# Seven PSUM banks, clears on VectorE and a split placement ahead of a narrow attention's first turn

## The chip, the cores and the metric

The kernel runs on one core of a Trainium2 chip. The metric is the device time of one execution in microseconds (us). The core has five engines that run side by side and wait for each other on semaphores: TensorE (PE), VectorE (DVE), ScalarE (ACT), GpSimd (POOL) and SyncE (SP), which here only issues DMAs.

## The reference

The input is x, 8 sequences of 512 tokens of 128 features, in float32. Four stages follow, each with a residual sum:

```
x = x + norm(L0_attn(norm(x)))   # causal attention, 16 heads of 8 features
x = x + norm(L0_ffn(norm(x)))    # weights rounded to -1, 0, 1; gelu; norm
x = x + norm(L1_attn(norm(x)))   # causal attention, 16 heads of 64 features
x = x + norm(L1_ffn(norm(x)))    # full attention, 16 heads of 8 features, and 4 experts
```

The two attentions with heads of 8 features are what matters here. For each head: `scores = q @ k.T / sqrt(8)`, a softmax over the keys, and the product with v.

## The kernel before

`build` (the end of the program) runs five blocks one after the other: `narrow_attention` with the names "first" (causal), the rounded feed-forward block, the wide attention, `narrow_attention` with the names "last" (not causal), and the experts. All five engines meet between two blocks.

`narrow_attention` takes one sequence per turn, in 8 turns. The 16 heads lie in 4 groups of 4 heads. A head takes 32 of the 128 partitions: q and k are split into a high and a low bf16 part, so that one matmul gives a score nearly in float32; in two more rows stand the high and the low part of minus the row's maximum, so that the same matmul also subtracts the maximum. For that the queries of a head are set apart: in the tile `q_alone` (two buffers, for even and odd turns) each head has its 32 partitions filled and the other 96 at zero.

A turn does the scores, exponentials and products of its own sequence, and among these the front steps of the next one and the tail steps of the one before. The sequence of the first turn has nothing to hide behind: each engine's function `before` runs its front steps alone. In order (list `FRONT`, and then the rest of `before`):

- `norm` and `xn`: VectorE makes mean and variance (the last of it is var_eps, L115), POOL the power that gives rstd (L121), VectorE the normalised tokens xn (L128).
- `xt`: PE turns xn (L580), ScalarE copies it out of PSUM (L492). In "last", POOL also keeps a copy of xn (L338).
- `proj0` to `proj3`: for each 128 tokens PE multiplies with the weights of q, k and v (L583), and VectorE drains the result with the bias added (L383, L385).
- `high` (ScalarE, L497) and `low` (VectorE, L392): the bf16 parts.
- `parts0` to `parts3`: for each group PE turns the parts of q and k (8 transposes, L593) and VectorE copies the result into `qkt` (L397).
- `place`: SP copies the queries from `qkt` to `q_alone`, 4 DMAs of 128 KB, one for each head's place, all groups in each (L276).
- row blocks: 16 times (2 groups of 8) PE computes scores of 128 queries against all keys for two heads (L548, and the mask at L552), and VectorE takes minus their maximum (L361). Two pairs of PSUM banks (0 to 3) alternate. After block 7 and block 15 VectorE splits a group's maxima (`split_maxima`, L368, L369).
- `max0`: PE turns the split maxima of group 0 (L600), ScalarE copies them out (L502), and SP places them in `q_alone` with 4 DMAs (L282). Here PE does so behind all 16 row blocks.

All steps in the list that use PSUM on the way (`xt`, `proj`, `parts`, `max`, and in turns `out`, `attn`, `wo`) go through one bank, 6. The class `Stage` numbers them: `fill` lets PE wait until the step before has been read out of the bank, `drain` lets the reader wait until the step has been written, `after` lets any engine wait until it has been read.

`q_alone` must be clear before it is filled. POOL clears buffer 0 at the start of the block (L309, behind some smaller clears), VectorE buffer 1 behind `parts3` (L432).

On SP the order is: the DMAs of `place`, those of `max0`, a wait for buffer 1's clear, and in "first" `load_rest`: the loads of all weights of the later stages (L1770, some 30 DMAs). SP issues in order, so the DMAs of the first turn come behind these.

The first turn starts with PE's wait for `max0`'s DMAs. Then PE computes scores of group 0 (L638) in banks 4 and 5, ScalarE takes exponentials (L482), and row blocks 16 and up and the front steps of the next sequence are set among them. Before the scores of group 1 PE waits for the DMAs of `max1`, and so on.

Of the kernel before, what the change touches and what calls it, by code (L numbers as in the profile page):

```python
# [11 lines left out]
P = 128  # L12
# [52 lines left out]
class Stage:  # L65
# [3 lines left out]
    def __init__(self, written, read, names, base):  # L69
        self.written, self.read, self.names, self.base = written, read, names, base  # L70
# [62 lines left out]
class Narrow:  # L133
# [3 lines left out]
    def __init__(self, core, name, tag, causal, ctx):  # L137
# [49 lines left out]
        self.q_alone_ready = sig("q_alone_ready", 16 * GH)  # L187
        self.row_scores = sig("row_scores", GROUPS * TILES * 2)
# [40 lines left out]
    def stage(self, kind, t):  # L229
        count = lambda k: len(self.staged(k))  # L230
        if kind == "before":
            base = 0
        elif kind == "first":
            base = count("before")
        else:
            base = count("before") + count("first") + (t - 1) * count("mid")
            if kind == "after":
                base = base - count("mid") + count("last")
        return Stage(self.stage_written, self.stage_read, self.staged(kind), base)
# [13 lines left out]
def narrow_attention(core, name, tag, causal, w_qkv, b_qkv, w_o, b_o, weights, result):  # L253
# [6 lines left out]
    ST, STAGE, OUT = 4, 6, 7  # L260
    ROWS = GROUPS * TILES * 2

    with ExitStack() as ctx:
# [40 lines left out]
        def _(pool):  # L304
# [4 lines left out]
            nc.gpsimd.memset(s.q_alone[:, 0, :, :], 0.0).then_inc(s.cleared[0].sem, 1)  # L309
# [40 lines left out]
        def _(dve):  # L350
# [21 lines left out]
            def step(chain, stage, name, t, b):  # L372
# [7 lines left out]
                elif name[:4] == "proj":  # L380
                    c = int(name[4:])
                    stage.drain(dve, name)
                    nc.vector.tensor_tensor(s.qk[:, c, :, :].rearrange("p a d -> p (a d)"), PS[:, STAGE, 0:2 * D],  # L383
                                            b_qkv[:, 0:2 * D], ALU.add)
                    nc.vector.tensor_tensor(s.v[:, b, c, :, 0:HD8],  # L385
                                            PS[:, STAGE, 2 * D:3 * D].rearrange("p (h e) -> p h e", e=HD8),
# [8 lines left out]
                elif name[:5] == "parts":  # L395
                    stage.drain(dve, name)
                    nc.vector.tensor_copy(s.qkt[:, b, int(name[5:]), :, :].rearrange("p a t -> p (a t)"),  # L397
                                          PB[:, STAGE, :]).then_inc(s.stage_read.sem, 1)
                elif name[:3] == "out":
                    c = int(name[3:])  # L400
                    stage.drain(dve, name)
                    heads = PS[:, STAGE, :].rearrange("p (h r) -> p h r", r=QUAD)
# [4 lines left out]
                elif name == "wo":  # L407
                    stage.drain(dve, name)
                    nc.vector.tensor_tensor(s.y[:, :, :], PS[:, STAGE, :].rearrange("p (c d) -> p c d", d=D),
# [64 lines left out]
        def _(act):  # L474
# [14 lines left out]
            def step(stage, name, t):  # L489
                if name == "xt":  # L490
                    stage.drain(act, name)
                    nc.scalar.activation(s.xt[:, :], PS[:, STAGE, :], ACT.Copy).then_inc(s.stage_read.sem, 1)  # L492
# [7 lines left out]
                elif name[:3] == "max":  # L500
                    stage.drain(act, name)
                    nc.scalar.activation(s.max_t[:, int(name[3:]), :], PB[0:2 * GH, STAGE, 0:SEQ],  # L502
                                         ACT.Copy).then_inc(s.stage_read.sem, 1)
                elif name == "attn":
                    stage.drain(act, name)
                    nc.scalar.activation(s.attn_t[:, :], PS[:, STAGE, :], ACT.Copy).then_inc(s.stage_read.sem, 1)
# [26 lines left out]
        def _(pe):  # L533
# [4 lines left out]
            def row_scores(t, b, n, first):  # L538

                g, c, half = n // (2 * TILES), n // 2 % TILES, n % 2  # L540
                if n == 0:
                    pe.wait_ge(s.q_alone_ready.sem, s.q_alone_ready.at(t, 16 * GH))
# [30 lines left out]
            def step(stage, name, t, b):  # L573
# [3 lines left out]
                if name == "xt":  # L577
                    pe.wait_ge(s.xn_ready.sem, s.xn_ready.at(t, 1))
                    for c in range(TILES):
                        last = nc.tensor.transpose(PS[:, STAGE, c * P:(c + 1) * P], s.xn[:, b, c, :], ident[:, :])  # L580
                elif name[:4] == "proj":
                    c = int(name[4:])
                    last = nc.tensor.matmul(PS[:, STAGE, 0:3 * D], s.xt[:, c * P:(c + 1) * P], w_qkv[:, :],  # L583
                                            start=True, stop=True)
                elif name[:5] == "parts":
# [4 lines left out]
                    for a, parts in enumerate((s.q_parts, s.k_parts)):  # L590
                        for c in range(TILES):
                            at = a * SEQ + c * P
                            last = nc.tensor.transpose(  # L593
                                PB[:, STAGE, at:at + P],
                                parts[:, c, GH * g:GH * (g + 1), :].rearrange("p h r -> p (h r)"), ident_b[:, :])
                elif name[:3] == "max":
                    g = int(name[3:])
                    pe.wait_ge(s.max_ready.sem, s.max_ready.at(t, g + 1))
                    for c in range(TILES):
                        last = nc.tensor.transpose(PB[0:2 * GH, STAGE, c * P:(c + 1) * P],  # L600
                                                   s.max_parts[:, g, c, :, :].rearrange("p j r -> p (j r)"),
                                                   ident_b[:, :])
                elif name[:3] == "out":
# [3 lines left out]
                    for g in range(GROUPS):  # L607
                        last = nc.tensor.transpose(PS[:, STAGE, g * P:(g + 1) * P],
                                                   s.out_t[:, b, g, c * P:(c + 1) * P], ident[:, :])
                elif name == "attn":  # L610
                    for c in range(TILES):
                        last = nc.tensor.transpose(PS[:, STAGE, c * P:(c + 1) * P], s.attn[:, c, :], ident[:, :])
                elif name == "wo":
                    for c in range(TILES):
                        last = nc.tensor.matmul(PS[:, STAGE, c * P:(c + 1) * P], s.attn_t[:, c * P:(c + 1) * P],
# [538 lines left out]
class Wide:  # L1154
# [84 lines left out]
    def stage(self, kind, t):  # L1239
# [8 lines left out]
        return Stage(self.stage_written, self.stage_read, self.staged(kind), base)  # L1248
# [577 lines left out]
```

## Time and profile before

| what | us |
|---|---|
| median of 3 runs | 2453.18 |
| lowest and highest of them | 2445.12, 2454.64 |
| the profiled execution | 2449.31 |
| its span | 2447.6 |
| PE busy | 2010.2 (82% of the span) |
| VectorE busy | 1712.7 (70%) |
| ScalarE busy | 1052.0 (43%) |
| POOL busy | 667.7 (27%) |

The median is what counts. The span goes from the first to the last instruction of the profiled execution; all rows below are of that execution, and their times count from the start of the span. "First" takes the beginning of the span and "last" begins at 1624 us. A busy share is a mean over stages that differ.

### The profile page before, as it was taken

The numbers are of one execution on the slowest core, as the hardware profiler recorded it, in microseconds if no ns is written. First come the engines' busy times: TensorE is split into PE (matmuls) and PEld (weight loads), VectorE is DVE, ScalarE is ACT, GpSimd is POOL, SyncE is SP. The second block draws the span as 40 slices with busy tenths as digits, with TensorE's granted clock in tenths as the row PEclk, the third lists the DMA queues.
The fourth block names the chain that finished last, engine by engine and source line by source line (L and its number), as shares of the span: only waits on it lengthen the run. The fifth ranks groups of instructions, "written<-read, shape, count | busy, mean of one in ns | idle before, by whom it ended". The sixth has DMA issues, their size and how long they took to land. (4 is left out here: it accounts for less than half of the span.)

```text
span 2447.6 us, 42292 instructions
## 1 busy us (share of the span) xinstructions
PE 2010.2 (82%) x12666; PEld 1003.9 (41%) x12666; DVE 1712.7 (70%) x3955; ACT 1052.0 (43%) x1981; POOL 667.7 (27%) x1138
## 2 busy tenths in 40 slices
PE   3688878868478988888888889847999999979996
PEld 1344444435334444443444345322233333327774
DVE  4477677757547787776767676847888888844666
ACT  0454555534124343433343333403666666644442
POOL 1122222225415554544444445520000000000000
PEclk9899999978779999999999999957999999989998
DMA  2400000000022221222122212100000000000000
GB/s 52 107 11 11 11 11 10 11 1 1 3 63 66 53 66 49 55 52 61 50 58 52 60 48 62 40 0 9 10 10 10 9 9 9 10 1 5 9 9 13
DMA packets 91642, 72.06 MB, mean 29 GB/s; under 512 B 22112, under 2 KB 89312, under 8 KB 91488
## 3 DMA queue, kind: packets, MB, share of 16 engines
q1 hardware_dynamic: 91488, 70.25, 11.7%
q8 instruction: 66, 1.08, 0.2%
q14 instruction: 88, 0.72, 0.1%
HBM read 8.60 MB, written 2.10 MB: 4 GB/s over the span
## 5 line engine op out<-in xcount | busy, mean ns | idle before, releaser
L482 ACT ACTIVATE last_probs<-banks 128x512 f32<-128x512 f32 x512 | 282.4, 595 | 155.3 <-PE banks L638 153.2
L361 DVE TENSOR_REDUCE last_neg_max<-banks 128x2 f32<-128x1024 f32 x256 | 309.4, 1221 | 54.8 <-PE banks L548 50.8
L1543 ACT ACTIVATE wide_probs<-banks 128x512 f32<-128x512 f32 (+1 forms) x384 | 200.9, 524 | 341.1 <-PE banks L1643 339.5
L1392 DVE TENSOR_REDUCE wide_neg_max<-banks 128x1 f32<-128x128 f32 (+3 forms) x512 | 229.8, 470 | 84.9 <-PE banks L1565 73.2
L482 ACT ACTIVATE first_probs<-banks 128x512 f32<-128x512 f32 (+1 forms) x384 | 190.3, 523 | 193.5 <-PE banks L638 192.8
L361 DVE TENSOR_REDUCE first_neg_max<-banks 128x2 f32<-128x256 f32 (+3 forms) x256 | 204.1, 821 | 84.0 <-PE banks L552 82.2
L1407 DVE RECIPROCAL wide_inverse<-banks 128x128 f32<-128x128 f32 x256 | 241.4, 946 | 9.7 <-PE banks L1588 9.4
L1643 PE MATMUL banks<-wide_q,wide_k 128*128 128x512 bf16 (+3 forms) x1024 | 208.3, 307 | 7.5 <-DMA wide_q<-wide_max_t 6.1
L638 PE MATMUL banks<-last_q_alone,last_qkt 128*128 128x512 bf16 x512 | 175.5, 388 | 19.2 <-ACT last_probs L482 7.3
L1577 PE MATMUL banks<-wide_probs,wide_v 128*64 128x512 f32 (+3 forms) x1024 | 185.3, 462 | 3.2 <-POOL wide_probs L1367 3.2
L548 PE MATMUL banks<-last_qkt,last_q_alone 128*128 128x512 bf16 x512 | 158.1, 392 | 22.0 <-DVE last_neg_max L361 13.0
L1438 DVE TENSOR_TENSOR wide_part_low<-banks,wide_part_high 128x512 bf16<-128x512 f32 x128 | 88.2, 689 | 122.5 <-ACT wide_part_high L1515 111.6
L1643 PEld LDWEIGHTS banks<-wide_q,wide_k 128*128 128x128 bf16 x1024 | 80.7, 99 | 207.8 <-issue 91.8
L1563 PE MATMUL banks<-wide_k,wide_q 128*128 128x128 bf16 (+3 forms) x512 | 146.0, 307 | 23.7 <-DVE wide_neg_max L1392 23.5
L638 PE MATMUL banks<-first_q_alone,first_qkt 128*128 128x384 bf16 (+3 forms) x512 | 132.1, 316 | 33.2 <-DMA first_q_alone<-first_max_t 20.1
L1361 POOL TENSOR_TENSOR wide_pool_carrier<-minus_half 128x1 f32<-128x1 f32 x192 | 40.4, 210 | 421.9 <-ACT wide_probs L1543 416.3
L1124 PEld LDWEIGHTS banks<-w,experts_hidden 128*128 128x128 f32 x1024 | 131.9, 192 | 56.4 <-issue 50.2
L548 PE MATMUL banks<-first_qkt,first_q_alone 128*128 128x384 bf16 (+3 forms) x512 | 132.8, 314 | 24.0 <-DVE first_neg_max L361 17.1
L1602 PE MATMUL banks<-wide_xt,wide_wk 128*128 128x512 f32 x128 | 79.9, 709 | 86.6 <-DVE wide_part_low L1438 86.6
L1515 ACT ACTIVATE wide_part_high<-banks 128x512 bf16<-128x512 f32 x128 | 76.4, 597 | 172.7 <-PE banks L1602 172.7
L1099 ACT ACTIVATE experts_hidden<-banks,b 128x512 f32<-128x512 f32 x128 | 88.0, 688 | 133.0 <-PE banks L1117 133.0
L1124 PE MATMUL banks<-w,experts_hidden 128*128 128x128 f32 x1024 | 134.2, 275 | 0.5
(277 smaller groups left out, 3707.3 us busy)
## 6 DMA issues: line engine op xcount, KB each, us to landing
wide_q<-wide_part_high SPq DMA_DIRECT2D x128, 128.0 KB, 2.4
wide_k<-wide_part_high SPq DMA_DIRECT2D x256, 64.0 KB, 2.0
wide_q<-wide_part_low SPq DMA_DIRECT2D x128, 64.0 KB, 2.0
wide_k<-wide_part_low SPq DMA_DIRECT2D x128, 64.0 KB, 2.0
first_q_alone<-first_qkt SPq DMA_DIRECT2D x32, 128.0 KB, 2.6
last_q_alone<-last_qkt SPq DMA_DIRECT2D x32, 128.0 KB, 2.6
first_q_alone<-first_max_t SPq DMA_DIRECT2D x128, 2.0 KB
wide_q<-wide_max_t SPq DMA_DIRECT2D x128, 2.0 KB
```

Of the source, the lines that this page charges most:

```text
L361: nc.vector.tensor_reduce(s.neg_max[:, g, c, 2 * half:2 * half + 2], PS[:, bank:bank + 2, 0:keys], AX.X, ALU.max, negate=True).then_inc(s. ...
L482: nc.scalar.activation(s.probs[:, n % KEPT * GH + j, 0:width], PS[:, ST + j % 2, 0:width], ACT.Exp, scale=scale).then_inc(s.exp_done.sem, 1)
L548: last = nc.tensor.matmul(PS[:, bank, 0:keys], s.q_alone[:, b, GH * g + 2 * half + h, c * P:(c + 1) * P], s.qkt[:, b, g, 1, 0:keys], start ...
L638: last = nc.tensor.matmul(PS[:, ST + j % 2, at:at + width], s.qkt[:, b, g, 1, k * P:(k + 1) * P], s.q_alone[:, b, GH * g + j, q0:q0 + widt ...
L1124: last = nc.tensor.matmul(PS[:, DOWN + c, e * D:(e + 1) * D], hidden[:, n % 4, c * P:(c + 1) * P], core.w2[:, e, f, :], start=f == 0, stop ...
L1392: nc.vector.tensor_reduce(s.neg_max[:, p, c, a:a + 1], PS[:, n % 2, 0:P * (c + 1)], AX.X, ALU.max, negate=True).then_inc(s.row_max.sem, 1)
L1407: nc.vector.reciprocal(s.inverse[:, c * P:(c + 1) * P], PS[:, SUMS, c * P:(c + 1) * P]).then_inc(s.inverted.sem, 1)
L1438: nc.vector.tensor_tensor(s.part_low[:, n % 2, p % 2, :], PS[:, STAGE, :], s.part_high[:, n % 2, p % 2, :], ALU.subtract).then_inc(s.stage ...
L1543: nc.scalar.activation(s.probs[:, sub, 0:width], PS[:, ST + i % 2, 0:width], ACT.Exp, scale=scale).then_inc(s.exp_done.sem, 1)
L1563: nc.tensor.matmul(PS[:, n % 2, 0:keys], s.q[:, 0, at, a, c * P:(c + 1) * P], s.k[:, 0, at, a, 0:keys], start=True, stop=False)
L1577: last = nc.tensor.matmul(PS[HD64 * a:HD64 * (a + 1), OUT + p % 2, q0:q0 + width], s.v[:, p % held, k, a, :], s.probs[:, u * 2 + a, at:at ...
L1643: last = nc.tensor.matmul(bank, s.k[:, half, pair % held, a, k * P:(k + 1) * P], s.q[:, half, pair % held, a, q0:q0 + width], start=half = ...
```

## The change

A `Stage` now has a list of banks, and a step uses bank number (its place in the order) modulo the length of the list. Ahead of the first turn the list has seven banks; in all turns it is bank 6 alone, as before. PE then waits only for the step that used the same bank, and for `xt` before a projection. Row blocks (banks 0 to 3) wait until `parts3` has been read.

POOL's clear of `q_alone` is gone. VectorE clears buffer 0 behind `xn`, half of buffer 1 behind `proj0`'s drain and the other half behind `proj1`'s.

SP places the queries of group 0 as soon as `parts0` has been copied, and those of groups 1 to 3 behind `parts3`: 8 DMAs of 32 and 96 KB in place of 4 of 128 KB. Row block 0 waits for the first four, row block 8 for the others. In later turns `place` is as before.

PE turns group 0's maxima behind row block 9, not behind block 15.

```diff
 class Stage:
+    def bank(self, name):
+        return self.banks[self.names.index(name) % len(self.banks)]
     def fill(self, pe, name):
-        k = self.names.index(name)
-        if not (isinstance(self.base, int) and self.base + k == 0):
+        k = self.names.index(name) - (len(self.banks) - 1)
+        if not isinstance(self.base, int) or self.base + k > 0:
             pe.wait_ge(self.read.sem, self.base + k)
...
+        banks = (6, 4, 5, 0, 1, 2, 3) if kind == "before" else (6,)
...
             # SP, before()
-                step(stage, "place", 0, 0)
+                for groups, last, placed in ((slice(0, 1), "parts0", s.first_alone[0]),
+                                             (slice(1, GROUPS), "parts3", s.first_alone[1])):
+                    stage.after(sp, last)
+                    for j in range(GH):
+                        rows = slice(QUAD * j, QUAD * (j + 1))
+                        sp.dma_start(alone[rows, groups, j, :], s.qkt[rows, 0, groups, 0, :]).then_inc(placed.sem, 16)
...
             # POOL
-            nc.gpsimd.memset(s.q_alone[:, 0, :, :], 0.0).then_inc(s.cleared[0].sem, 1)
...
             # VectorE, before()
+                clears = {"xn": (0, 0, HEADS), "proj0": (1, 0, HEADS // 2), "proj1": (1, HEADS // 2, HEADS)}
                 for name in s.FRONT:
                     step(chain, stage, name, 0, 0)
-                nc.vector.memset(s.q_alone[:, 1, :, :], 0.0).then_inc(s.cleared[1].sem, 1)
+                    if name in clears:
+                        b, first, end = clears[name]
+                        clear = nc.vector.memset(s.q_alone[:, b, first:end, :], 0.0)
+                        if end == HEADS:
+                            clear.then_inc(s.cleared[b].sem, 1)
...
             # PE, before()
+                stage.after(pe, "parts3")
                 for n in range(2 * 2 * TILES):
                     row_scores(0, 0, n, True)
-                step(stage, "max0", 0, 0)
+                    if n == 2 * TILES + 1:
+                        step(stage, "max0", 0, 0)
```

## Rows read from the trace of the kernel before

**Rows 1.** Waits of PE, 1624 to 1686: total us, times, longest.

```profile
PE banks L548 <- DMA last_q_alone<-last_qkt: 5.8, 1, 5.8
...
PE banks L638 <- DMA last_q_alone<-last_max_t: 4.2, 1, 4.2
```

**Rows 2.** Timeline, "last": start us, us, engine, line, operation, out<-in, count, [idle before].

```profile
1625.80 6.93 POOL L309 MEMSET last_q_alone<- 128x8192 bf16 x1
...
1627.28 5.47 DVE L115 TENSOR_SCALAR last_front_var_eps<-last_front_mean_var 128x4 f32<-128x4 f32 x1
...
1633.88 1.12 DVE L128 TENSOR_SCALAR last_xn<-tokens,last_front_mean_var,last_front_rstd 128x128 f32<-128x128 f32 x4 [1.13 <-POOL last_front_rstd L121]
```

**Rows 3.** Timeline, the four projections of "last".

```profile
1636.98 1.65 PE L583 MATMUL banks<-w_qkv_d,last_xt 128*128 128x384 f32 x2 [0.75 <-ACT last_xt L492]
...
1638.67 0.42 DVE L383 TENSOR_TENSOR last_qk<-banks,b_qkv_d 128x256 f32<-128x256 f32 x1 [3.67 <-PE banks L583]
...
1645.75 0.42 DVE L383 TENSOR_TENSOR last_qk<-banks,b_qkv_d 128x256 f32<-128x256 f32 x1 [1.74 <-PE banks L583]
...
1646.09 0.28 DVE L385 TENSOR_TENSOR last_v<-banks,b_qkv_d 128x128 f32<-128x128 f32 x1
```

**Rows 4.** Timeline, parts and placement of "last".

```profile
1648.95 0.59 PE L593 MATMUL banks<-ident_b,last_q_parts 128*128 128x128 bf16 x4 [3.23 <-DVE last_k_parts L392]
...
1650.00 0.69 DVE L397 COPY last_qkt<-banks 128x1024 bf16<-128x1024 bf16 x1 [1.20 <-PE banks L593]
...
1655.46 0.69 DVE L397 COPY last_qkt<-banks 128x1024 bf16<-128x1024 bf16 x1 [1.13 <-PE banks L593]
...
1656.57 2.65 SPq L276 DMA_DIRECT2D last_q_alone<-last_qkt  x4
...
1656.95 3.47 DVE L432 MEMSET last_q_alone<- 128x4096 uint32 x1 [0.80 <-issue]
...
1661.19 1.89 PE L548 MATMUL banks<-last_qkt,last_q_alone 128*128 128x512 bf16 x4 [5.77 <-DMA last_q_alone<-last_qkt]
```

**Rows 5.** Timeline, "first": placement, maxima and the loads.

```profile
13.58 1.50 DVE L115 TENSOR_SCALAR first_front_var_eps<-first_front_mean_var 128x4 f32<-128x4 f32 x1
...
39.86 2.69 SPq L276 DMA_DIRECT2D first_q_alone<-first_qkt  x4
...
52.85 0.18 DVE L369 TENSOR_TENSOR first_max_parts<-first_neg_max,first_max_parts 128x16 bf16<-128x16 f32 x1
...
57.88 0.39 PE L600 MATMUL banks<-ident_b,first_max_parts 128*8 128x128 bf16 x4
...
58.91 2.58 SPq L282 DMA_DIRECT2D first_q_alone<-first_max_t  x4
...
91.94 9.56 SPq L282 DMA_DIRECT2D first_q_alone<-first_max_t  x8
...
96.50 1.03 PE L638 MATMUL banks<-first_q_alone,first_qkt 128*128 128x512 bf16 x2 [15.78 <-DMA first_q_alone<-first_max_t]
```
**Rows 6.** Timeline, group 0's maxima and the first turn of "last".

```profile
1671.84 0.18 DVE L369 TENSOR_TENSOR last_max_parts<-last_neg_max,last_max_parts 128x16 bf16<-128x16 f32 x1
...
1680.00 0.59 PE L600 MATMUL banks<-ident_b,last_max_parts 128*8 128x128 bf16 x4
...
1683.05 0.17 DVE L115 TENSOR_SCALAR last_front_var_eps<-last_front_mean_var 128x4 f32<-128x4 f32 x1
...
1684.81 1.03 PE L638 MATMUL banks<-last_q_alone,last_qkt 128*128 128x512 bf16 x2 [4.22 <-DMA last_q_alone<-last_max_t]
...
1686.74 1.23 DVE L361 TENSOR_REDUCE last_neg_max<-banks 128x2 f32<-128x1024 f32 x1 [3.52 <-PE banks L548]
```

**Rows 7.** DMA issues by tile: count, KB each, median us to landing.

```profile
wide_k<-wide_part_high SPq DMA_DIRECT2D x256, 64.0 KB, 2.0
...
last_q_alone<-last_qkt SPq DMA_DIRECT2D x32, 128.0 KB, 2.6
```

**Rows 8.** Tile last_q_alone: duration ns min/median/max, first and last start us.

```profile
L548 PE MATMUL banks<-last_qkt,last_q_alone x512: 379/379/634, 1661.2 to 2148.0; 128*128 128x512 bf16 x171
```

More of the change, by code:

```diff
@@ L287, in before @@
                 sp.wait_ge(s.cleared[0].sem, 1)
-                step(stage, "place", 0, 0)
+                alone = s.q_alone[:, 0, :, :].rearrange("p (g j) t -> p g j t", j=GH)
+                for groups, last, placed in ((slice(0, 1), "parts0", s.first_alone[0]),
[4 more added lines that the diff above has]
+                        sp.dma_start(alone[rows, groups, j, :], s.qkt[rows, 0, groups, 0, :]).then_inc(placed.sem, 16)
                 step(stage, "max0", 0, 0)
@@ L397, in step @@
                     nc.vector.tensor_copy(s.qkt[:, b, int(name[5:]), :, :].rearrange("p a t -> p (a t)"),
-                                          PB[:, STAGE, :]).then_inc(s.stage_read.sem, 1)
+                                          PB[:, stage.bank(name), :]).then_inc(s.stage_read.sem, 1)
                 elif name[:3] == "out":
@@ L401, in step @@
                     stage.drain(dve, name)
-                    heads = PS[:, STAGE, :].rearrange("p (h r) -> p h r", r=QUAD)
+                    heads = PS[:, stage.bank(name), :].rearrange("p (h r) -> p h r", r=QUAD)
                     chain.link(nc.vector.reciprocal(s.inverse[:, c, :], heads[:, :, HD8]))
@@ L491, in step @@
                     stage.drain(act, name)
-                    nc.scalar.activation(s.xt[:, :], PS[:, STAGE, :], ACT.Copy).then_inc(s.stage_read.sem, 1)
+                    nc.scalar.activation(s.xt[:, :], PS[:, stage.bank(name), :], ACT.Copy).then_inc(s.stage_read.sem, 1)
                 elif name == "high":
@@ L501, in step @@
                     stage.drain(act, name)
-                    nc.scalar.activation(s.max_t[:, int(name[3:]), :], PB[0:2 * GH, STAGE, 0:SEQ],
+                    nc.scalar.activation(s.max_t[:, int(name[3:]), :], PB[0:2 * GH, stage.bank(name), 0:SEQ],
                                          ACT.Copy).then_inc(s.stage_read.sem, 1)
@@ L505, in step @@
                     stage.drain(act, name)
-                    nc.scalar.activation(s.attn_t[:, :], PS[:, STAGE, :], ACT.Copy).then_inc(s.stage_read.sem, 1)
+                    nc.scalar.activation(s.attn_t[:, :], PS[:, stage.bank(name), :], ACT.Copy).then_inc(s.stage_read.sem, 1)
             def before():
@@ L540, in row_scores @@
                 g, c, half = n // (2 * TILES), n // 2 % TILES, n % 2
-                if n == 0:
-                    pe.wait_ge(s.q_alone_ready.sem, s.q_alone_ready.at(t, 16 * GH))
+                if isinstance(t, int) and t == 0:
+                    if n % (2 * TILES) == 0 and g < 2:
+                        pe.wait_ge(s.first_alone[g].sem, 16 * GH)
+                elif n == 0:
+                    pe.wait_ge(s.q_alone_ready.sem, s.q_alone_ready.at(t, 0))
                 if n >= 2 or not first:
@@ L579, in step @@
                     for c in range(TILES):
-                        last = nc.tensor.transpose(PS[:, STAGE, c * P:(c + 1) * P], s.xn[:, b, c, :], ident[:, :])
+                        last = nc.tensor.transpose(PS[:, stage.bank(name), c * P:(c + 1) * P], s.xn[:, b, c, :], ident[:, :])
                 elif name[:4] == "proj":
                     c = int(name[4:])
-                    last = nc.tensor.matmul(PS[:, STAGE, 0:3 * D], s.xt[:, c * P:(c + 1) * P], w_qkv[:, :],
+                    if len(stage.banks) > 1:
+                        stage.after(pe, "xt")
+                    last = nc.tensor.matmul(PS[:, stage.bank(name), 0:3 * D], s.xt[:, c * P:(c + 1) * P], w_qkv[:, :],
                                             start=True, stop=True)
@@ L593, in step @@
                             last = nc.tensor.transpose(
-                                PB[:, STAGE, at:at + P],
+                                PB[:, stage.bank(name), at:at + P],
                                 parts[:, c, GH * g:GH * (g + 1), :].rearrange("p h r -> p (h r)"), ident_b[:, :])
@@ L599, in step @@
                     for c in range(TILES):
-                        last = nc.tensor.transpose(PB[0:2 * GH, STAGE, c * P:(c + 1) * P],
+                        last = nc.tensor.transpose(PB[0:2 * GH, stage.bank(name), c * P:(c + 1) * P],
                                                    s.max_parts[:, g, c, :, :].rearrange("p j r -> p (j r)"),
@@ L607, in step @@
                     for g in range(GROUPS):
-                        last = nc.tensor.transpose(PS[:, STAGE, g * P:(g + 1) * P],
+                        last = nc.tensor.transpose(PS[:, stage.bank(name), g * P:(g + 1) * P],
                                                    s.out_t[:, b, g, c * P:(c + 1) * P], ident[:, :])
@@ L611, in step @@
                     for c in range(TILES):
-                        last = nc.tensor.transpose(PS[:, STAGE, c * P:(c + 1) * P], s.attn[:, c, :], ident[:, :])
+                        last = nc.tensor.transpose(PS[:, stage.bank(name), c * P:(c + 1) * P], s.attn[:, c, :], ident[:, :])
                 elif name == "wo":
                     for c in range(TILES):
-                        last = nc.tensor.matmul(PS[:, STAGE, c * P:(c + 1) * P], s.attn_t[:, c * P:(c + 1) * P],
+                        last = nc.tensor.matmul(PS[:, stage.bank(name), c * P:(c + 1) * P], s.attn_t[:, c * P:(c + 1) * P],
                                                 w_o[:, :], start=True, stop=True)
```

17 lines of the change are left out of this document (9 added, 8 removed).

## The prediction

> **What bounds the kernel now.** I took the chain of waits first: it ends in the last stage and never reaches the two narrow attentions, so it says nothing here. The change touches only the stretch ahead of the first turn of each of them (tags "first" and "last"); the 8 turns of each, and the three other stages, keep their code. In such a stretch little runs side by side, so I read the waits of PE there and then the timeline. In "last" the two waits that the reader is to see are for DMAs: 5.8 us until the queries are placed, 4.2 us until group 0's maxima are [rows 1]. Ahead of them lies a chain in three pieces. VectorE's var_eps takes 5.47 us and ends at 1632.75, just after the end of POOL's clear of q_alone (1625.80 + 6.93 = 1632.73); xn waits for POOL's rstd behind it until 1633.88 [rows 2]. Then four projections take turns with their drains, 2.36 us each, from 1638.67 to 1646.37 for the drains [rows 3]. Then four "parts" steps take turns with their copies, and the placement waits for the last copy (1656.15) [rows 4]. In "first" the same pieces stand, and one wait more: 15.78 us at 96.50 for the maxima of group 1 [rows 5]. Those DMAs stand on SP behind the loads of all later weights, which start when max0 has been issued (58.91 + 2.58 = 61.49) and hold SP until 91.94. So in "first" the time is set by when max0 goes out on SP, not by PE.
>
> **The change, part by part.**
>
> *Clear of q_alone off POOL.* POOL reaches rstd as soon as var_eps is there. Var_eps takes 0.17 us where POOL is idle [rows 6], so "last" gains 5.47 − 0.17 = 5.30 us, "first" 1.50 − 0.17 = 1.33 us [rows 5]. If var_eps were late for another reason it would gain nothing; two clears and two var_eps that end together speak against that.
> The Trainium skill ("SBUF — State Buffer", Who interferes with whom) says that VectorE and POOL share one pair of ports, which an instruction of VectorE's two-port modes or of POOL holds whole, and that VectorE's own clears don't contend; rows 2 agree with the first, and no run here shows the second. By it the new clear doesn't meet POOL's copy of xn in "last".
>
> *The clears on VectorE.* The clear of buffer 0 stands behind xn. Before, the clear of the same size (buffer 1) took 3.47 us on VectorE [rows 4]. In "last" xn ends at 1633.88 + 1.12 = 1635.00 and the first drain starts at 1638.67 [rows 2, 3]; turning, ScalarE's copy and the projection lie between, so 3.67 us cover 3.47. Hidden, with 0.2 to spare; what the clear takes beyond that is paid one for one. The two halves of buffer 1, 1.74 us each, stand behind the drains of proj0 and proj1 and are not hidden, see next. Where the whole one stood before (beside the wait for the placement) it cost nothing.
>
> *Projections in four banks.* PE needs 1.65 us for one projection [rows 3]; without any overlap the four would be ready 0, 1.65, 3.30 and 4.95 us after the first. A drain takes 0.62 us (1645.75 to 1646.37). So VectorE sets the pace: 4 × 0.62 + 2 × 1.74 = 5.96, and 0.2 allowed for five hand-overs: 6.2 us from the first drain's start to the last's end, where it was 7.70. Gain 1.5 us in each block. With clears that cost nothing PE would set 4.95 + 0.62 = 5.6; that is 0.6 more.
>
> *Parts in four banks, group 0 placed alone.* High and low parts are as before. The first copy ends 1.74 us after the first turning's start (1650.00 + 0.69 − 1648.95), the fourth ended 7.20 us after it [rows 4]. SP now issues group 0 behind the first: 5.46 us gained in each block. The DMAs shrink from 128 to 32 KB: 128 KB land in 2.6 us, 64 KB in 2.0 [rows 7]. I take 0.65 us, bounds 0 and 1.3 (another step of the same size). PE also waits for the fourth copy. Without overlap it ends 3 × 1.05 us later than the first, 4.9 us after the start; the placement lands at 1.74 + 0.42 (SP's delay, 1656.15 to 1656.57) + 4.62 − 0.65 = 6.1 us. The placement is what ends last, as before. SP now issues eight DMAs in place of four, 2.65 us more; the second four are wanted eight maxima later (8 × 1.23 us by the row of one maximum [rows 6]), and max0's DMAs come about then too, so nobody waits.
>
> *Group 0's maxima amid the row blocks.* The row blocks are paced by VectorE's maxima and keep their length. The split of group 0 ends at 1672.02 in "last" (1671.84 + 0.18), but PE turned it at 1680.00, behind all 16 blocks, and its first score had to wait until 1684.81 [rows 6]. Turned behind block 9, the transposes run while VectorE is in group 1's maxima, and the DMAs land before block 15 ends. PE goes on at 1680.00 (shifted): 4.81 us gained. What is late next is VectorE: split and norm keep it until 1683.22, while the first maximum of the turn would be ready at 1686.74 − 4.81 = 1681.93, so 1.29 us of its 3.52 us of idle cover turn into delay. Block 17 doesn't want that maximum, only block 18 does; I take 0.3 of it (bounds 0 and 1.29), so 4.5.
>
> *Sums.* "last": 5.30 + 1.5 + 5.46 + 0.65 + 4.5 = 17.4 us. "first": SP's issue of max0 comes 1.33 + 1.5 + 5.46 + 0.65 = 8.94 us earlier with the row blocks, and its turning can start at the split's end, 53.03, in place of 57.88, 4.85 us earlier [rows 5]: 13.8 us. The 30.4 us of weight loads then start and end 13.8 us earlier. PE's way there shrinks by the same pieces (8.94 us, and a pause for max0 as in "last"), so the 15.8 us stay. Together 31.2 us. The profiled execution took 2449.31 us, so 2418.1; the median of the runs shown lies 3.9 us higher, which makes 2422.0. I say 2420.
>
> **The rivals.**
>
> *A, dear clears.* No instruction of VectorE ends its wait on the clear's end in the old kernel, so 3.47 us is only what its row says. POOL's row for the same bytes is 6.93 us [rows 2], the upper bound. Then each block pays 6.93 − 3.67 = 3.3 us on the first clear and 3.5 on the halves. Together 13.6: 2431.7. Against it: the same row states half the elements, as uint32. I take the row.
> The Trainium skill ("VectorE: DVE Perf Modes", Zero memsets can be issued as uint32 (trn2)) says that a clear takes one cycle per element; with 0.96 GHz from its table that is an estimate of 4.27 us where the row has 3.47, and the gain would be some 2 × (0.6 + 0.8) = 2.8 us smaller, 2420.9. The row differs from the rule, and no row before bears on which is right.
>
> *B, the loads stay where they were.* If the weight loads end at 91.94 whatever their start (held by something that I don't see), "first" gains nothing: 2449.3 − 17.4 = 2431.9. For it: SP is blocked for long in them. Against: they follow max0 without a gap, and nothing else moves data then.
>
> *C, the other side.* PE no longer pauses ahead of the turn. The row-block matmul is seen at 634 ns and at 379 ns [rows 8], as its two levels (1.2 and 2.4 GHz) make it. If PE, arriving from VectorE-paced row blocks with much idle time between them, kept the slow level through the first turn, 64 row blocks' matmuls and as many scores (512 of each in 8 turns) would cost 128 × 0.255 = 33 us per turn. One such turn eats the whole gain; both make it 2449.3 − 31.2 + 66 = 2484. Against it: the old kernel enters the turn from the same blocks and a pause on top, and the median of that matmul over all turns is still 379.
>
> *D, the split placement does nothing.* If block 0 in effect waits for all eight DMAs, it starts 3.3 us later in each block (SP free of the first four at 4.8 us, then 4.62 more, against 6.1): 2424.7.
>
> **How the numbers follow.** Forecast 0.70, A 0.12, B 0.08, D 0.05, C 0.05. The forecast's own range: plus 1.3 (no gain in landing), 1.0 (VectorE late) and the median's 3.9; minus 1.3, 1.2 (clears without cost) and 4.2 (the fastest run shown against the profiled one): 2411 to 2424. A and B reach to 2432, so 2410 to 2433 for 8 in 10. About 0.5% (12 us) can be told from no change. Forecast, A, B and D all lie below 2441: faster 0.93. C leaves 0.04 for no change and 0.03 for slower.
>
> **What would show it.** Right: var_eps at 0.17 us in both blocks; drains of a projection with a clear between, 6.2 us in all; SP's first placement behind the first parts copy; PE without a wait for max_t at its first score; the wait of 15.8 us still there in "first", some 13.8 us earlier. Wrong: the second drain more than 2.5 us after the first (A); the loads' end near 92 us (B); 634-ns matmuls some 10 us into a first turn (C); block 0 starting over 7 us after the first parts turning (D).

## The result and the profile after

The kernel after takes 2397.71 us (median, 2395.65 to 2399.25), beside 2451.30 for the kernel before in the same rounds: a ratio of 0.9776, interval 0.9755 to 0.9796. That is 53.6 us less, where 31.2 were forecast, and below the range of 2410 to 2433. The profiled execution took 2399.25 us, with a span of 2397.5, 50.1 less than the span before.

The prediction's terms first. This is the timeline of the kernel after at the start of "first" (columns as in rows 2), which answers to [rows 5]:

```profile
13.37 0.17 DVE L119 TENSOR_SCALAR first_front_var_eps<-first_front_mean_var 128x4 f32<-128x4 f32 x1
...
31.54 5.21 SPq L300 DMA_DIRECT2D first_q_alone<-first_qkt  x8
...
44.72 2.57 SPq L288 DMA_DIRECT2D first_q_alone<-first_max_t  x4
...
78.54 7.74 SPq L288 DMA_DIRECT2D first_q_alone<-first_max_t  x5
...
83.09 1.04 PE L661 MATMUL banks<-first_q_alone,first_qkt 128*128 128x512 bf16 x2 [16.33 <-DMA first_q_alone<-first_max_t]
```

SP issues max0 at 44.72 instead of 58.91, its queue is through the loads at 78.54 instead of 91.94, and group 1's first score stands at 83.09 instead of 96.50, still behind a wait of 16.3 us: 13.4 us earlier, as that part of the sum has it (13.8).

The same view of "last", which answers to [rows 2, 3, 4, 6]:

```profile
1594.33 0.17 DVE L119 TENSOR_SCALAR last_front_var_eps<-last_front_mean_var 128x4 f32<-128x4 f32 x1
...
1595.63 1.11 DVE L132 TENSOR_SCALAR last_xn<-tokens,last_front_mean_var,last_front_rstd 128x128 f32<-128x128 f32 x4 [1.13 <-POOL last_front_rstd L125]
...
1597.55 3.47 DVE L446 MEMSET last_q_alone<- 128x4096 uint32 x1 [0.80 <-issue]
1600.94 0.36 DVE L394 TENSOR_TENSOR last_qk<-banks,b_qkv_d 128x256 f32<-128x256 f32 x1
...
1601.87 1.76 DVE L446 MEMSET last_q_alone<- 128x2048 uint32 x1 [0.38 <-issue]
...
1603.55 0.36 DVE L394 TENSOR_TENSOR last_qk<-banks,b_qkv_d 128x256 f32<-128x256 f32 x1
...
1606.97 0.28 DVE L396 TENSOR_TENSOR last_v<-banks,b_qkv_d 128x128 f32<-128x128 f32 x1
...
1609.82 0.59 PE L614 MATMUL banks<-ident_b,last_q_parts 128*128 128x128 bf16 x4 [5.91 <-DVE last_k_parts L403]
...
1615.49 1.02 PE L567 MATMUL banks<-last_qkt,last_q_alone 128*128 128x512 bf16 x4 [2.10 <-DMA last_q_alone<-last_qkt]
...
1633.82 0.79 PE L661 MATMUL banks<-last_q_alone,last_qkt 128*128 128x512 bf16 x2
...
1640.60 0.72 PE L599 MATMUL banks<-ident,last_xn 128*128 128x128 f32 x4 [1.43 <-DVE last_xn L132]
```

Var_eps takes 0.17 us. The drains go from 1600.94 to 1607.25, 6.3 us (6.2 forecast, 7.70 before). From the first turning of the parts to block 0 it is 5.67 us (6.1 forecast, 12.24 before). The first score has no wait for max_t, and comes 18.33 us behind block 0 instead of 23.62.

Now the whole span, cut at ScalarE's copies of xt (the second and the eighth of a narrow stage, the first and the eighth of the wide one). Each row has the stretch, its length, then the busy time (and number of instructions) of PE, PEld, VectorE, ScalarE and POOL, and at the end PE's granted clock, the DMA engines' busy share and GB/s. The three rows are the turns of "first", the turns of the wide stage, and the stretch from there into "last". Before:

```profile
70.86:426.43 355.57, 280.85 (x2421) 144.00 (x2420) 243.62 (x543) 180.52 (x371) 81.49 (x179) 0.94 0.09 23
...
666.79:1461.82 795.03, 681.80 (x4074) 339.99 (x4076) 565.39 (x1232) 289.63 (x548) 360.98 (x652) 0.95 0.23 56
1461.82:1692.14 230.32, 165.03 (x922) 79.25 (x923) 156.50 (x309) 60.17 (x115) 88.19 (x148) 0.83 0.12 30
```

After:

```profile
56.41:417.42 361.01, 287.20 (x2421) 147.16 (x2420) 243.93 (x543) 180.09 (x370) 81.49 (x179) 0.92 0.09 22
...
657.88:1429.52 771.64, 674.45 (x4074) 337.56 (x4076) 564.64 (x1232) 289.71 (x549) 360.85 (x652) 0.96 0.23 58
1429.52:1641.35 211.83, 161.51 (x922) 79.76 (x923) 154.13 (x311) 60.08 (x115) 81.27 (x147) 0.88 0.13 33
```

Up to 70.86 us it gained 14.4 (56.41), and in the stretch that holds the start of "last" 18.5: 32.9 together, near the 31.2. The turns of "first" took 5.4 longer. And the seven turns of the wide attention, in which the change has no line, took 23.4 less. That is the surprise. (The stretches not shown took 0.1 us longer, 1.8 longer in the turns of "last", and 1.0 less; with them it is the 50.1.)

In the wide loop, the waits of VectorE for "issue" (us in total, times, longest), that is, for nothing that the profile shows; each is called a stall below. Before:

```profile
DVE wide_part_low L1438 <- issue: 10.8, 5, 2.3
DVE wide_neg_max L1392 <- issue: 10.0, 5, 2.2
```

After there is none. The ten come in five pairs, one pair about every 116 us. One such pair in the kernel before, on the timeline:

```profile
1037.56 0.29 DVE L1392 TENSOR_REDUCE wide_neg_max<-banks 128x1 f32<-128x128 f32 x1 [1.95 <-issue]
...
1040.12 0.69 DVE L1438 TENSOR_TENSOR wide_part_low<-banks,wide_part_high 128x512 bf16<-128x512 f32 x1 [2.27 <-issue]
...
1040.86 2.08 PE L1602 MATMUL banks<-wide_xt,wide_wk 128*128 128x512 f32 x2 [4.32 <-DVE wide_part_low L1438]
```

PE stands 4.32 us behind two such stalls, and works at a granted clock of 0.72 in the 10 us that follow (1040 to 1050), where the 10 us ahead have 0.94. Part 3 of the page says what was moved meanwhile, queue q14 (VectorE's instructions): packets, MB, share. Before and after:

```profile
q14 instruction: 88, 0.72, 0.1%
```

```profile
q14 instruction: 63, 0.52, 0.1%
```

25 packets of 8.2 KB (0.72 MB / 88) fewer. And PE's waits for part_low over the whole loop (us, times, longest), before, then after:

```profile
PE banks L1602 <- DVE wide_part_low L1438: 79.5, 56, 4.4
```

```profile
PE banks L1625 <- DVE wide_part_low L1461: 62.6, 56, 2.5
```

16.9 us less wait, and 7.4 us less busy time of PE for the same 4074 matmuls in the rows above, at a clock of 0.96 for 0.95: together 24.3, the 23.4 within 1 us.

### The profile page after: what moved, and what is told of

The parts are those of the page before. It is cut to its first block and busy times, and to the rows that moved or that the text cites. A ratio compares the mean times of both kernels' runs of the same rounds, so it can differ in the third digit from the quotient of the medians.

```text
span 2397.5 us, 42312 instructions
## 1 busy us (share of the span) xinstructions
PE 2001.9 (83%) x12666; PEld 1003.6 (42%) x12666; DVE 1711.3 (71%) x3959; ACT 1051.5 (44%) x1981; POOL 653.8 (27%) x1136
## 5 line engine op out<-in xcount | busy, mean ns | idle before, releaser
L567 PE MATMUL banks<-last_qkt,last_q_alone 128*128 128x512 bf16 x512 | 158.8, 393 | 16.3 <-DVE last_neg_max L372 10.0
L661 PE MATMUL banks<-first_q_alone,first_qkt 128*128 128x384 bf16 (+3 forms) x512 | 132.1, 316 | 29.4 <-DMA first_q_alone<-first_max_t 16.3
L586 PE MATMUL banks<-last_probs,last_v 128*9 128x512 f32 x1024 | 134.5, 598 | 0.2 <-ACT last_out_t L503 0.2
```

Source lines behind the costliest of these rows:

```text
L567: last = nc.tensor.matmul(PS[:, bank, 0:keys], s.q_alone[:, b, GH * g + 2 * half + h, c * P:(c + 1) * P], s.qkt[:, b, g, 1, 0:keys], start ...
L586: last = nc.tensor.matmul(PS[QUAD * j:QUAD * j + HD8 + 1, OUT, q0:q0 + width], s.v[:, b, k, GH * g + j, :], s.probs[:, n % KEPT * GH + j, ...
L661: last = nc.tensor.matmul(PS[:, ST + j % 2, at:at + width], s.qkt[:, b, g, 1, k * P:(k + 1) * P], s.q_alone[:, b, GH * g + j, q0:q0 + widt ...
```

## The experiments

The theory: VectorE fetches its program in blocks, and a loop stalls where it lies across one block too many. Counted in the program as it is built, 1090 VectorE instructions stand ahead of the wide loop (322 instructions) before and 1092 after, since the change has two clears more in "first". With blocks of 128 and some 60 instructions ahead of the program, the loop starts 126 into a block before and touches four blocks; after, it starts at 0 and touches three. The 128 and the 60 are fitted to the two traces; the runs test them. The rival: an edit of the change itself shortens the wide stage.

**Only the place in the program.** N one-column clears of an unused tile on VectorE at the start of "first", in the kernel before:

```diff
                 if causal:
+                    for k in range(N):
+                        nc.vector.memset(core.pad[:, k:k + 1], 0.0)
                     dve.wait_ge(core.x_first.sem, 16)
```

N = 2 puts the wide loop at 0, N = 50 at 48 (48 + 322 = 370, three blocks), N = 70 at 68 (390, four).

> The kernel before with two one-column VectorE clears of an unused tile at the start of the first block, while VectorE waits for the input. Theory P (placement of VectorE's instructions): the wide attention's loop is shifted by two instructions as in the changed kernel, VectorE's two waits of some 2 us per turn on nothing but its own instructions are gone, the wide attention takes some 24 us less, the whole some 2427 us (2420 to 2434). Rival C (the faster wide attention comes from the changed stretches, by the phase of TensorE's clock or earlier loads): no change, 2446 to 2455 us.

> As pad2 with 50 such clears. Theory P, with VectorE's instructions fetched in blocks of 128 and the loop of 322 instructions staying in place when it lies in three of them: the loop starts 48 instructions into a block (48 + 322 = 370, under 384), so as pad2, some 2427 us (2418 to 2436). Rival C: 2446 to 2455 us. Rival P2 (any shift of two only, an odd chance): anything.

> As pad2 with 70 such clears. Theory P with blocks of 128: the wide loop starts 68 instructions into a block (68 + 322 = 390, over 384), lies in four blocks, and VectorE waits for its instructions twice in each of the turns of the loop as in the kernel before; the loop of 'last' (72 + 327 = 399) now does so too, and that of 'first' (1 + 329 = 330) no longer: 2440 to 2465 us, at least 15 us over pad2. Rival (padding helps by itself, or what was there before was noise of one build): as pad2.

| kernel | us | ratio to before | wide turns | packets on q14 |
|---|---|---|---|---|
| 2 pads | 2422.96 | 0.9889 (0.9872 to 0.9905) | 767.7 | 63 |
| 50 pads | 2431.50 | 0.9922 (0.9906 to 0.9939) | 769.5 | 64 |
| 70 pads | 2446.78 | 0.9971 (0.9956 to 0.9987) | 777.7 | 89 |

All three times lie within their expected ranges. Two instructions that do nothing are worth 29.6 us. At 70 the stalls are back in part, and stand elsewhere, two of them in "last":

```profile
DVE wide_neg_max L1394 <- issue: 8.3, 4, 2.2
...
DVE last_front_stats L57 <- issue: 5.9, 2, 3.0
```

The turns of "last", whose loop then touches four blocks, took 383.7 us instead of 374.2. The rival falls. The loop of "first" bears the theory out in its stalls, but not in its time: in the kernel before it touches four blocks and has two stalls (3.1 and 3.0 us, at first_front_stats), with 70 pads it touches three and has none, and yet its turns took 364.8 us, the longest of all kernels here.

**The change less two instructions.** The kernel after, but in "first" buffer 1 is cleared by POOL behind rstd; the wide loop is back at 126:

```diff
-                    if name in clears:
+                    if name in clears and not (causal and name[:4] == "proj"):
...
                 s.front_norm.power(nc, pool, 0)
+                if causal:
+                    nc.gpsimd.memset(s.q_alone[:, 1, :, :], 0.0).then_inc(s.cleared[1].sem, 1)
```

> The changed kernel, but in 'first' buffer 1 of q_alone is cleared by POOL behind rstd, not by VectorE: two VectorE instructions fewer, so the wide loop stands where it stood before the change. Theory P: the stretch ahead of the first turn is some 2 us shorter (VectorE is rid of two clears), the wide attention takes some 24 us more, the whole 2412 to 2424 us (changed kernel: 2397.7). Rival C (the gain in the wide attention belongs to the shorter stretches): 2392 to 2398 us.

2430.04 us (2421.76 to 2434.74; ratio 0.9918, 0.9902 to 0.9935), wide turns 797.2, ten stalls of 21.0 us in all, 89 packets. The theory holds for the wide stage, but the sum was above the expectation, since the start of "first" got dearer too. Its timeline:

```profile
15.34 6.92 POOL L355 MEMSET first_q_alone<- 128x8192 bf16 x1
...
15.42 7.49 DVE L132 TENSOR_SCALAR first_xn<-tokens,first_front_mean_var,first_front_rstd 128x128 f32<-128x128 f32 x4 [1.14 <-POOL first_front_rstd L125]
```

Xn takes 7.49 us instead of 1.12: VectorE's tensor_scalar is held by POOL's clear until that ends (22.26), as var_eps was before [rows 2]. The Trainium skill ("SBUF — State Buffer", Who interferes with whom) has this as an exclusive lock on a port pair that the two engines share; the trace agrees.

**All of the change, at the old place.** The kernel after with N = 126 of the pads above:

> The kernel after with 126 one-column memsets of an unused tile on VectorE ahead of the first stage, which moves the wide loop back to the place it has in VectorE's program in the kernel before (counted in blocks of 128 instructions, 126 of the way into one) and, 126 being two short of a block, the first and last loops also to their places in before; all banks, clears, placements and maxima are as in after. Theory: the seven wide turns are 793 to 798 us again with the ten stalls for instructions in them and some 88 instruction packets on q14, and the pads themselves delay the first stage by 3 to 5 us (70 of them cost about 2.3): 2419 to 2427 us, so that the change without this accident of placement is worth 24 to 34 us on this kernel. Rival (the wide stage gained from an edit of the change and only by chance where the pads and the POOL clear suggested otherwise): wide turns 767 to 772 and 2397 to 2402 us.

2429.96 us (2425.01 to 2436.13; ratio 0.9918, 0.9893 to 0.9943), wide turns 793.3, 89 packets, and in the waits of VectorE:

```profile
DVE wide_part_low L1463 <- issue: 10.1, 5, 2.0
DVE wide_neg_max L1417 <- issue: 9.9, 5, 2.0
```

The time is 3 us above the expectation, the rest is as expected. At the old place the change gains 24.6 us on the kernel before in the same rounds (2454.56). The pads themselves cost some 3.4: the second xt of "first" stood at 61.54, and at 58.13 in the same kernel without pads (a later run, below; 56.41 in the trace above). So without the gain of place the change is worth about 24.6 + 3.4 = 28 us.

**The parts alone**, each in the kernel before; one execution each, and the kernel before took 2462.93 us beside them, 11.6 more than its median above, so their traces are compared rather than their times. The hunks of the change's diff that stay, in this order: those of `banks` and `bank`; the clears; the split of `place`; max0.

```diff
+        banks = (6, 4, 5, 0, 1, 2, 3) if kind == "before" else (6,)
```

> The kernel before with the seven banks alone in the preludes of both narrow blocks; VectorE's program keeps its length, so the wide loop stays where it was. Theory (program placement decides the wide stage): the projections run one behind the other (4.83 us for the eight matmuls, as in the kernel after) and the four parts are filled ahead of their copies, together some 6 to 7 us less per block, 12 to 14 in all: about 2438 us beside 2451 for before, with the seven turns of the wide loop at 793 to 797 us and stalls for instructions still in them. Rival (the seven banks or the work they move are what shortened the wide stage): wide turns at 770 to 773 and about 2414 us.

```diff
+                clears = {"xn": (0, 0, HEADS), "proj0": (1, 0, HEADS // 2), "proj1": (1, HEADS // 2, HEADS)}
```

> The kernel before with the clears alone moved: buffer 0 behind xn and buffer 1 in halves behind the first two projections, all on VectorE. This adds two VectorE instructions ahead of the wide loop. Theory (placement): var_eps is free of POOL's clear (1.33 us in the first block, 5.30 in the last); the first clear with the idle time ahead of it is 4.27 us and the halves 2.14 each, dearer than the gaps that cover them by 0.4 to 0.6 us at each place, so the two preludes give 4 to 5 us together; the wide stage gives 23 to 24 us besides, with its seven turns at 768 to 773 and no stalls for instructions: 2421 to 2427 us. Rival (the wide stage gained by the banks, the split or the moved maxima): wide turns at 793 to 797, and 2445 to 2448 us.

```diff
-                step(stage, "place", 0, 0)
+                for groups, last, placed in ((slice(0, 1), "parts0", s.first_alone[0]),
+                                             (slice(1, GROUPS), "parts3", s.first_alone[1])):
...
```

> The kernel before with the placement of the lone queries alone split (four DMAs behind parts0, four behind parts3), everything else as before. Theory: block 0 of the first turn then waits for the copy of parts3 instead of the landing of the eight DMAs, some 5 us earlier in each block, and the turn behind it keeps what the maxima do not take back: 2440 to 2446 us, wide turns at 793 to 797. Rival (the split does nothing, because the later placements land at the same time and block 16 waits for them): within 2 us of 2451.

```diff
+                    if n == 2 * TILES + 1:
+                        step(stage, "max0", 0, 0)
```

> The kernel before with max0 alone moved between row blocks 17 and 18. Theory: in the last block the wait for max_t goes (4.5 us), and in the first the loads behind max0 on SP start earlier, so that the first score waits some 4.9 us less: about 2442 us, wide turns at 793 to 797. Rival (the turns give it back, as PE's first scores only wait for the next thing, the high and low of the second front): 2449 to 2452 us.

Lengths in us, between the same copies of xt as above (start to the second of "first"; its turns; wide turns; from there to the second of "last"):

| kernel | us | start | first's turns | wide turns | to "last" |
|---|---|---|---|---|---|
| before | 2449.31 | 70.9 | 355.6 | 795.0 | 230.3 |
| banks alone | 2438.66 | 64.4 | 360.5 | 795.8 | 222.9 |
| clears alone | 2415.53 | 71.1 | 359.3 | 764.6 | 224.6 |
| split alone | 2450.65 | 69.2 | 359.5 | 797.1 | 227.1 |
| max0 alone | 2442.80 | 65.9 | 360.6 | 793.9 | 224.4 |
| after | 2399.25 | 56.4 | 361.0 | 771.6 | 211.8 |

The wide turns follow the place alone: only "clears" adds instructions on VectorE, and only there do they fall. The banks give 6.5 and 7.4 at the start and in "last" (6 to 7 expected for each), max0 5.0 and 5.9 (4.9 and 4.5). The clears gain 5.7 in "last" and nothing in "first"; their time is some 5 us under the expected range, and the wide turns 3 us under theirs. The split gives 1.7 and 3.3, not 5, and its time is some 5 us over the range. Its timeline shows why:

```profile
1658.68 0.69 DVE L404 COPY last_qkt<-banks 128x1024 bf16<-128x1024 bf16 x1 [1.13 <-PE banks L603]
1660.17 3.47 DVE L439 MEMSET last_q_alone<- 128x4096 uint32 x1 [0.80 <-issue]
1663.56 9.36 DVE L368 TENSOR_REDUCE last_neg_max<-banks 128x2 f32<-128x1024 f32 x8
```

Alone, it takes away the wait for the placement that hid buffer 1's clear, which the first maximum then waits for, from 1659.37 to 1663.56: 4.2 us, not 3.47. The sum of the four is 12.9 for the start and 22.2 for "last"; together they gave 14.4 and 18.5.

**Clears where they hold nobody.** Pool_clear points to a faster kernel, since the same lock stands at the start of the wide stage. In the kernel after:

```profile
643.68 3.51 POOL L1346 MEMSET wide_q<- 128x4096 bf16 x1 [2.58 <-POOLq L724]
...
645.10 2.12 DVE L119 TENSOR_SCALAR wide_front_var_eps<-wide_front_mean_var 128x4 f32<-128x4 f32 x1
655.50 1.12 DVE L132 TENSOR_SCALAR wide_xn<-tokens,wide_front_mean_var,wide_front_rstd 128x128 f32<-128x128 f32 x4 [8.28 <-POOL wide_front_rstd L125]
```

Var_eps ends at 647.22, with POOL's first clear (643.68 + 3.51 = 647.19); POOL has three more clears to do before rstd, and xn waits 8.28 us for that.

Three kernels ran together: the kernel after once more; with the four wide clears on VectorE, behind xn and behind the first part_low; and with, besides, buffer 1 of both narrow blocks cleared by POOL behind xn.

> The kernel after once more, beside the two that follow, to see what its first stage does in another execution. Between the second xt copy of the first stage and its last one it took 361.0 us at a granted clock of 0.92, the kernel before 355.6 at 0.94; the kernels with one part alone 359.3 to 360.6, and the one with two idle instructions, which changes no wait there, 357.5. Theory: the change itself does not lengthen these turns, they come out anywhere from 353 to 362 us with the clock, so this run falls in that band and its length goes with the clock (0.92 near 361, 0.95 near 353). Rival: the earlier start makes the turns longer by its own account, and they come out at 361 us within 1 us at the same clock of 0.92. About 2398 us by either.

```diff
-            nc.gpsimd.memset(s.q[:, 1, :, :, :], 0.0)
-            nc.gpsimd.memset(s.k[:, 1, :, :, :], 0.0).then_inc(s.cleared.sem, 1)
...
+                    if name == "xn":
+                        nc.vector.memset(s.q[:, 1, :, :, :], 0.0)
+                        nc.vector.memset(s.k[:, 1, :, :, :], 0.0).then_inc(s.cleared.sem, 1)
...
```

> The kernel after, with the wide stage's four clears (4096 columns of q and of k, and two of 2048 columns on two partitions) taken from POOL, where they stand ahead of the stage's first rstd, to VectorE: two behind xn, two behind the first part_low. In the kernel after the wide xn waits 8.28 us for rstd behind these clears, and var_eps takes 2.12 us instead of 0.17 beside them. Theory: a VectorE tensor_scalar beside a POOL memset waits for its end and the rstd is only queued, so both go: the wide stage starts some 9 us earlier, VectorE's clears lie in its idle 4.66 and 2.79 us at the most 1 to 2 us over; four more VectorE instructions leave the wide loop within three fetched blocks. 2388 to 2391 us with wide turns at 768 to 773. Rival: the placements of the part maxima wait for the later clears, and it stays at 2396 to 2399.

```diff
+                    pool.wait_ge(s.xn_ready.sem, s.xn_ready.at(0, 1))
+                nc.gpsimd.memset(s.q_alone[:, 1, :, :], 0.0).then_inc(s.cleared[1].sem, 1)
```

> As the run before it, and in both narrow blocks the clear of buffer 1 goes back to POOL, but behind xn (in the run where POOL cleared it behind rstd, xn itself was held for 7.49 us instead of 1.12). VectorE's two halves of 2.14 us each go out from between the projection drains. Theory: of VectorE's operations only the tensor_scalar is held by a POOL memset, so the drains follow TensorE, whose eighth matmul ends at about 23.9 us: the last drain ends some 2.4 us earlier in each block, 2383 to 2387 us. Rival: POOL's 6.92 us hold VectorE's clear of buffer 0 or the drains as well, and the block gains nothing or loses up to 3 us: 2388 to 2396 us.

| kernel | us | ratio to before | first's turns | wide turns |
|---|---|---|---|---|
| after, again | 2394.55 | 0.9760 (0.9743 to 0.9777) | 359.5 | 767.9 |
| wide clears | 2391.00 | 0.9740 (0.9723 to 0.9757) | 359.3 | 769.6 |
| all clears | 2383.20 | 0.9720 (0.9699 to 0.9740) | 357.5 | 769.6 |

With the wide clears moved:

```profile
644.38 0.17 DVE L119 TENSOR_SCALAR wide_front_var_eps<-wide_front_mean_var 128x4 f32<-128x4 f32 x1
645.67 1.11 DVE L132 TENSOR_SCALAR wide_xn<-tokens,wide_front_mean_var,wide_front_rstd 128x128 f32<-128x128 f32 x4 [1.12 <-POOL wide_front_rstd L125]
```

The stage's first xt comes 9.0 us earlier than in the run beside it (648.05, 657.05), as expected; of that 3.6 us are left in the medians, whose intervals overlap. With all clears moved, in "first":

```profile
16.29 6.92 POOL L358 MEMSET first_q_alone<- 128x8192 bf16 x1 [1.21 <-DVE first_xn L132]
...
17.03 3.47 DVE L447 MEMSET first_q_alone<- 128x4096 uint32 x1 [0.80 <-issue]
21.18 0.42 DVE L397 TENSOR_TENSOR first_qk<-banks,b_qkv_a 128x256 f32<-128x256 f32 x1 [0.68 <-PE banks L603]
```

POOL's 6.92 us lie beside VectorE's own clear (3.47, as without it) and the drains (0.42): neither is held. Of what stood beside a POOL clear in these traces, only the tensor_scalars (var_eps and xn) were. This kernel, 11.4 us below the one after in the same rounds, is the fastest that ran.

## Why the prediction was wrong

- The step that failed stands in its first paragraph: "the 8 turns of each, and the three other stages, keep their code". They do, but the code behind the two added clears moved by two instructions, and the sum took nothing for that. It was worth 23.4 us in the wide turns, about the whole difference to the forecast (53.6 - 31.2 = 22.4). It could have been looked for: the ten stalls for "issue" in the wide loop and the 88 packets stood in the profile before.
- Without it the change gained 50.1 - 23.4 = 26.7 us in the traces, and about 28 with the loop at its old place, for 31.2 forecast. That this is so near is in part luck: the two starts gave 32.9, and the turns of "first" and "last" took back 5.4 and 1.8, which the sum also put at nothing.
- Var_eps: the two gains, 5.30 and 1.33 us, were right to 0.01 (0.17 us in both blocks).
- The clears: mis-sized, 3.47 and 1.74 forecast. A clear's row leaves out the idle stretch ahead of it, 0.80 and 0.38 us in each: 4.27 and 2.14. In "last" xn ends at 1596.74 and the first drain starts at 1600.94, 4.20 us later instead of 3.67: 0.5 us paid. It is the value that rival A's second paragraph names. The Trainium skill ("VectorE: DVE Perf Modes", Zero memsets can be issued as uint32 (trn2)) had it, one cycle per element; row and idle stretch together agree with the estimate of 4.27 that the prediction works out from that. The 0.80 stood in [rows 4] and was read as no part of the clear.
- Projections: 6.3 for 6.2, but not term by term: two clears cost 0.8 us more than the sum has, and the drains overlap a little (four of 0.62 and two clears of 2.14 would make 6.8). The prediction's sign of dear clears did show: the second drain starts 2.61 us after the first in "last" (1600.94, 1603.55) and 2.68 in "first", over its 2.5. Of rival A's two sizes it is the smaller, 2.14 for a half; the upper bound of 3.5 did not come.
- Parts and placement: 12.24 - 5.67 = 6.6 us gained in "last" for 5.46 + 0.65 = 6.1.
- Max0: 23.62 - 18.33 = 5.3 in "last" up to the first score, for 4.8 in the sum; the rest of it is that the first maximum follows block 0 after 0.63 us instead of 1.07. VectorE was late, but not where the sum has it: PE waits 1.43 us for the next sequence's xn at 1640.60, where it waited 0.45 before. From block 0 to there it is 25.11 us for 30.28, so 5.2 of the 5.3 are left, and 4.5 were forecast. In "first" the chain from SP's max0 over the loads to group 1's score carried 13.4 of 13.8, so rival B is out.
- Rival C: TensorE at its slower level in the first turn did not come in "last"; its turns took 375.9 us for 374.2, at a granted clock of 1.00. In "first" the turns took 5.4 us more at a clock of 0.92 for 0.94, with PE's busy time 6.35 us longer for the same work. Over all kernels here these turns took from 353.4 to 364.8 us, and the two, fifty and seventy pads, which change none of their waits but where the code lies, alone from 357.5 to 364.8. The kernel after once more made 359.5 at 0.93, half a microsecond outside the band of that run's rival. On the other side, max0 alone gives back in these turns all 5.0 us that it gains ahead of them (360.6). Whether the earlier start lengthens them, or they only come out so, stays open.
- Rival D: block 0 starts 5.67 us behind the first turning, not over 7.

## What to carry to other kernels

A change that adds or removes instructions on an engine moves every loop behind it in that engine's program. Before giving a gain or a loss in an untouched stage to the change, compare its stalls for "issue" and the instruction queue's packets in both profiles, and try a few idle instructions: here two were worth more than 1%. And in these traces a clear on POOL was free beside VectorE's drains and clears, but not beside its tensor_scalars.

## What the runs showed of the hardware

Stalls of about 2 us in the wide loop, two a turn in five of its seven turns, depended on where that loop of 322 instructions starts: at 126 and 68 of a block of 128 they are there (at 68 one a turn, in four turns), at 0 and 48 not. The Trainium skill ("Runtime: NRT & Kernel Launch", Instruction fetch mechanics) says that a taken branch whose target is not in the fetched window stalls until it is; the runs agree with that, but not with its blocks of 16 KiB, since the packets here have 8.2 KB.

The window's size was not measured by itself. That a loop stalls when it touches more than three blocks of 128 instructions fits all places tried for the wide loop (0, 2, 4, 48, 68, 126; 2 and 4 in the last two kernels) and the two narrow loops as well: the one of "first" (329 instructions) starts at 59 before, at 109 with 50 pads and at 1 with 70, and stalls but in the last; the one of "last" (327) starts at 2 before and at 72 with 70 pads, and stalls only there. Two blocks of 256 do not fit: with the same fit to before and after, the wide loop would touch two with 70 pads, as it would after, and yet it stalled. Another rule that fits all this can't be excluded.

The stalls cost a little more than they last: 20.8 us of them went with 23.4 us, since PE also worked 7.4 us longer behind them, at the lower clock of the rows above.
